# Unequal panel chunks in the last two column blocks, new slots for them, and the first rows' addition moved to GpSimd, in a graph layer of 5120 rows

### What does this kernel compute?

```python
# x: (5120, 64), adj: (5120, 5120), all fp32
e = concatenate([par_u[0]*par_u[1]*(diag_u[:,None]*x[:2048] @ W_u) + x[:2048],
                 par_i[0]*par_i[1]*(diag_i[:,None]*x[2048:] @ W_i) + x[2048:]])
h = adj @ (adj.T @ e)
mu, var = mean(h, -1), var(h, -1)
r = (h - mu) * rsqrt(var + 1e-5) * ln_gamma + ln_beta + x
out = layernorm(x + r)          # over the 64 columns of a row
```

### What does the change do?

The last two blocks cut their panels into chunks of 24 and 16 in place of 20 and 20 (`CUT`); in the other blocks they stay 20 and 20. The slots of those two blocks get the sizes of their chunks: block PREV's first eight go through three places in `turned` in place of four, and the later ones through other stretches of freed panels. The batches of the normalisation are 12, 12, 8 and 8 panels in place of 8, 12, 12 and 8. For batches 0 and 1 the addition `add_c` is done by GpSimd in place of VectorE. The product of the last chunk's first four slots stands ahead of both batches (before: two slots, batch 0, one slot, batch 1), and `LATE` has five and three slots of PREV in place of four and four. Near the start, y of block 0 is turned one transpose earlier and y of block 3 four transposes later, block 2's second `move_sums` stands ahead of block 3's `copy_y`, and the `multiply` calls of block 3 stand otherwise among the products of block 2. Six warming products at the start in place of eight, and two in place of four before the last batches.

```diff
@@ -34,7 +34,8 @@
     BATCH = 8
     NBATCH = NT // BATCH
     PA = NT // 2
-    PW = PA // 2 * Q
+    CUT = [PA] * (NB - 2) + [PA + SUP] * 2
+    PW = (PA + SUP) // 2 * Q
     GA = 2
     SLOT = GA * PA * Q
     SA = [w // (GA * Q) for w in WIDTH]
@@ -45,8 +46,8 @@
     R = 4
     LAST, PREV = NB - 1, NB - 2
     FREE = FIRST[PREV] + SA[PREV]
-    LATE = [(PREV, 8, 12), (LAST, 0, 8), (PREV, 12, 16), (LAST, 8, 16)]
-    NORM = [(0, 8), (8, 12), (20, 12), (32, 8)]
+    LATE = [(PREV, 8, 13), (LAST, 0, 8), (PREV, 13, 16), (LAST, 8, 16)]
+    NORM = [(0, 12), (12, 12), (24, 8), (32, 8)]
     NU = n_users // P
     UB = n_users // (P * SUP)
     assert D == 64 and PA % SUP == 0 and NU % BATCH == 0 and R <= SA[0] and SA[PREV] == SA[LAST] == 8 and PREV % 2 != LAST % 2
@@ -60,7 +61,7 @@
 
         ring = sb("ring", [P, 2 * NT * W])
         turned = sb("turned", [P, R * SLOT])
-        h_sums = sb("h_sums", [P, 2 * 4 * PW])
+        h_sums = sb("h_sums", [P, NT // 2 * P])
         h_new = [sb(f"h_new{i}", [P, PW]) for i in range(2)]
         x_all = sb("x_all", [P, NT * D])
         e_all = sb("e_all", [P, NT * D])
@@ -227,17 +228,35 @@
                     return n + k - k0
                 n += k1 - k0
 
-        def slot(n):
-            late = n - FREE
-            if 0 <= late < 8 or 12 <= late < 16:
-
-                at = HALF[PREV] * NT * W + late % 12 * SLOT
-                return ring[:, at:at + SLOT]
-            if late >= 16:
-
-                at = HALF[LAST] * NT * W + (late - 16) * SLOT
-                return ring[:, at:at + SLOT]
-            return turned[:, (n % R) * SLOT:(n % R + 1) * SLOT]
+        def chunk_of(b, k):
+
+            return (0, CUT[b]) if k < SA[b] else (CUT[b], NT - CUT[b])
+
+        def slot(b, k):
+            size = GA * chunk_of(b, k)[1] * Q
+            if b < PREV:
+                at = number(b, k) % R * SLOT
+            elif b == PREV and k < 8:
+                at = k % 3 * size
+            elif b == PREV:
+
+                at = (k - 8 if k < 13 else k - 11) * size
+                return first_panels(PREV)[:, at:at + size]
+            elif k < 4:
+
+                at = 5 * GA * (NT - CUT[PREV]) * Q + k * size
+                return first_panels(PREV)[:, at:at + size]
+            elif k < 7:
+                at = (k - 4) * size
+            elif k == 7:
+                return first_panels(PREV)[:, 0:size]
+            else:
+                at = (k - 8) * size
+                return first_panels(LAST)[:, at:at + size]
+            return turned[:, at:at + size]
+
+        def first_panels(b):
+            return ring[:, HALF[b] * NT * W:(HALF[b] * NT + CUT[b]) * W]
 
         def y_of(b, c, dh):
 
@@ -248,16 +267,21 @@
             by_part = y_rep[b % 2][:, 0:2 * WIDTH[b]].rearrange("p (c m h d) -> p c h m d", c=2, h=2, d=Q)
             return by_part[Q * g:Q * (g + 1), c, dh]
 
-        def sums_of(chunk, g):
-
-            return h_sums[:, 4 * PW * chunk:4 * PW * (chunk + 1)].rearrange("p (t g i) -> p g t i", g=4, i=Q)[:, g]
+        def sums_of(b, chunk, g):
+
+            t, n = chunk_of(b, chunk * SA[b])
+            return h_sums[:, t // 2 * P:(t + n) // 2 * P].rearrange("p (t g i) -> p g t i", g=4, i=Q)[:, g]
 
         def moved(b, chunk):
 
             return 8 * (b - 1) + 4 * chunk if b < LAST else 8 * (PREV - 1) + 4
 
         def sums_in(b, chunk, g):
-            return h_ps(b, chunk)[g][:, 0:PW].rearrange("p (t i) -> p t i", i=Q)
+            return h_ps(b, chunk)[g][:, 0:chunk_of(b, chunk * SA[b])[1] // 2 * Q].rearrange("p (t i) -> p t i", i=Q)
+
+        def sums_new(b, chunk, n):
+
+            return h_new[n % 2][:, 0:chunk_of(b, chunk * SA[b])[1] // 2 * Q].rearrange("p (t i) -> p t i", i=Q)
 
         def x_batch(k):
             return x_all[:, k * BATCH * D:(k + 1) * BATCH * D]
@@ -351,9 +375,9 @@
                     pool.wait_ge(h_moved, n + 1)
                     if b >= 2:
 
-                        pool.wait_ge(h_added, moved(b - 1, chunk) + g + 1)
-                    to = sums_of(chunk, g)
-                    nc.gpsimd.tensor_tensor(to, h_new[n % 2][:, :].rearrange("p (t i) -> p t i", i=Q), to,
+                        pool.wait_ge(h_added, moved(PREV, 0) if b == PREV else moved(b - 1, chunk) + g + 1)
+                    to = sums_of(b, chunk, g)
+                    nc.gpsimd.tensor_tensor(to, sums_new(b, chunk, n), to,
                                             ALU.add).then_inc(h_added, 1)
 
 
@@ -366,11 +390,18 @@
                 if 4 <= b < 4 + NBATCH:
                     center_c(b - 4)
 
+            def add_c(k):
+                pool.wait_ge(gz_ready[k], 1)
+                pool.wait_ge(c_ready, NBATCH)
+                nc.gpsimd.tensor_tensor(rows_of(x_all, k), rows_of(gz_all, k), rows_of(x_all, k), ALU.add).then_inc(z_ready[k], 1)
+
             def scale_z(k):
                 pool.wait_ge(rstd2_ready[k], 1)
                 z = by_panel(rows_of(x_all, k))
                 nc.gpsimd.tensor_tensor(z, z, on_rows(panels_of(rstd2, k)), ALU.mult).then_inc(out_ready[k], 1)
 
+            add_c(0)
+            add_c(1)
             scale_z(0)
             scale_z(1)
             scale_z(2)
@@ -409,13 +440,13 @@
                 act.wait_ge(t_used, number(b, SA[b] * (chunk + 1) - 1) + 1)
                 for g in range(4):
                     if b == 0:
-                        nc.scalar.copy(sums_of(chunk, g), sums_in(b, chunk, g)).then_inc(h_out, 1)
+                        nc.scalar.copy(sums_of(b, chunk, g), sums_in(b, chunk, g)).then_inc(h_out, 1)
                     else:
                         n = moved(b, chunk) + g
                         if n >= 2:
 
                             act.wait_ge(h_added, n - 1)
-                        nc.scalar.copy(h_new[n % 2][:, :].rearrange("p (t i) -> p t i", i=Q), sums_in(b, chunk, g)).then_inc(h_moved, 1)
+                        nc.scalar.copy(sums_new(b, chunk, n), sums_in(b, chunk, g)).then_inc(h_moved, 1)
 
             copy_y(0)
             move_sums(0, 0)
@@ -427,7 +458,11 @@
             copy_y(2, 0)
             move_sums(1, 1)
             copy_y(2, 1)
-            for b in range(2, NB):
+
+            move_sums(2, 0)
+            move_sums(2, 1)
+            copy_y(3)
+            for b in range(3, NB):
                 move_sums(b, 0)
                 if b < LAST:
                     copy_y(b + 1)
@@ -542,24 +577,30 @@
 
             def turn(b, k):
                 n = number(b, k)
-                chunk, at = k // SA[b], GA * Q * (k % SA[b])
+                at = GA * Q * (k % SA[b])
+                t, panels_n = chunk_of(b, k)
                 if at == 0:
-                    for s in range(NS // 2 * chunk, NS // 2 * (chunk + 1)):
+                    for s in range(t // SUP, (t + panels_n) // SUP):
                         landed(dve, b, s)
-                if n >= FREE + 16:
-
-                    dve.wait_ge(t_ready, FREE + 12)
-                elif n >= FREE + 12:
-                    dve.wait_ge(t_used, n - 12 + 1)
-                elif n >= FREE + 8:
+                if b == LAST and k >= 8:
+
+                    dve.wait_ge(t_ready, FREE + 13)
+                elif b == PREV and k >= 13:
+                    dve.wait_ge(t_used, FREE + k - 10)
+                elif b == LAST and k == 7:
+                    dve.wait_ge(t_used, FREE + 2)
+                elif b == LAST and k >= 4:
                     dve.wait_ge(t_used, FREE)
                 elif n >= FREE:
 
                     dve.wait_ge(t_ready, FREE)
+                elif b == PREV:
+
+                    dve.wait_ge(t_used, n - 2)
                 elif n >= R:
                     dve.wait_ge(t_used, n - R + 1)
-                of = panels(b)[:, PA * chunk:PA * (chunk + 1), at:at + GA * Q]
-                nc.vector.transpose(slot(n).rearrange("p (m t i) -> p t m i", i=Q, m=GA),
+                of = panels(b)[:, t:t + panels_n, at:at + GA * Q]
+                nc.vector.transpose(slot(b, k).rearrange("p (m t i) -> p t m i", i=Q, m=GA),
                                     of.rearrange("p t (m j) -> p t m j", j=Q)).then_inc(t_ready, 1)
 
             def turn_y(b):
@@ -603,12 +644,12 @@
                 nc.vector.reciprocal(panels_of(rstd, k), panels_of(sd, k)).then_inc(rstd_ready, 1)
 
 
-            y_after = {R: 0, FIRST[1] + R: 1, FIRST[2] + 2: 2}
+            y_after = {R - 1: 0, FIRST[1] + R: 1, FIRST[2] + 2: 2}
             for b in range(4, LAST):
                 y_after[FIRST[b - 1] + SA[b - 1] + R] = b
 
             y_after[FREE + 8] = LAST
-            y_after[FIRST[3]] = 3
+            y_after[FIRST[3] + R] = 3
             for b in range(NB):
                 for k in range(2 * SA[b] if b < PREV else SA[b] if b == PREV else 0):
                     if number(b, k) in y_after:
@@ -616,7 +657,7 @@
                     turn(b, k)
                     if (b, k) == (1, 3):
                         make_tail()
-                    if 3 <= b < 3 + NBATCH and k == SA[b] + 4:
```

(33 more changed lines are left out.)

### Where does the old version spend its time?

One profiled execution on the slowest core, in us unless ns is written; L12 is line 12 of the kernel. 1 busy time (PEld: TensorE's weight loads), 2 busy tenths in 40 slices (PEclk: granted clock), 3 DMA queues, 4 the chain that ended last, 5 costly groups with the idle time before them and its releaser, 6 DMA issues.

```text
span 397.6 us, 15194 instructions
## 1 busy us (share of the span) xinstructions
PE 383.9 (97%) x7054; PEld 254.8 (64%) x7054; DVE 268.7 (68%) x277; ACT 103.5 (26%) x255; POOL 85.9 (22%) x99
## 2 busy tenths in 40 slices
PE   8989999999999999999999999999999999999990
PEld 8867766566666656666665666556566666666770
DVE  4887552755638493856649394855758493999865
ACT  2121310401250260152017014301610260152232
POOL 2300030303059220304030330403040221302021
PEclk9999999999999999999999999999999999999995
DMA  7999999999992979989897988889788988300011
GB/s 232 350 348 355 385 387 385 386 386 386 380 379 73 346 247 320 302 277 316 287 325 234 358 275 299 283 279 329 277 304 275 340 266 304 108 3 3 3 68 66
DMA packets 61301, 108.63 MB, mean 273 GB/s; under 512 B 2220, under 2 KB 15149, under 8 KB 61239
## 3 DMA queue, kind: packets, MB, share of 16 engines
q1 hardware_dynamic: 60928, 107.52, 78.4%
q10 hardware_dynamic: 310, 0.15, 0.1%
HBM read 106.35 MB, written 1.31 MB: 271 GB/s over the span
## 4 chain that ended last, share of the span: by engine, by line
PE 79%; DVE 15%; issue 2%; ACT 2%; POOL 0%; DVEq 0%
PE psum L729 40%; PE psum L774 33%; DVE turned L562 10%; DVE ring L562 3%; PE psum L715 2%; ACT y_rep L405 1%; PE psum L791 1%; PE psum L809 1%; PE psum L799 1%; PE psum L705 1%; DVE stat L597 1%; POOL h_sums L356 0%; DVE turned L629 0%; DVE x_all L635 0%; DVE y_rep L639 0%
## 5 line engine op out<-in xcount | busy, mean ns | idle before, releaser
L562 DVE STREAM_TRANSPOSE turned<-ring 128x1280 f32<-128x1280 f32 x140 | 198.4, 1477 | 70.9 <-PE psum L774 70.9
L729 PE MATMUL psum<-ring,e_all 128*64 128x256 f32 (+1 forms) x1760 | 179.4, 361 | 1.4 <-DMA ring<-in_adj_dram 0.7
L774 PE MATMUL psum<-turned,y_rep 32*64 32x320 f32 x4480 | 160.7, 431 | 1.8 <-ACT y_rep L405 1.1
L729 PEld LDWEIGHTS psum<-ring,e_all 128*64 128x64 f32 x1760 | 119.3, 137 | 62.3 <-issue 12.3
L774 PEld LDWEIGHTS psum<-turned,y_rep 32*64 32x64 f32 x4480 | 98.0, 132 | 60.0 <-issue 8.1
L356 POOL TENSOR_TENSOR h_sums<-h_new,h_sums 128x320 f32<-128x320 f32 x72 | 60.3, 872 | 274.0 <-ACT h_new L418 274.0
L405 ACT COPY y_rep<-y_own 32x256 f32<-32x256 f32 (+1 forms) x152 | 59.5, 391 | 92.2 <-DVE y_own L572 90.4
L418 ACT COPY h_new<-psum 128x320 f32<-128x320 f32 x72 | 29.0, 428 | 156.9 <-PE psum L774 138.0
L572 DVE STREAM_TRANSPOSE y_own<-psum 128x256 f32<-128x256 f32 (+1 forms) x11 | 4.6, 418 | 41.8 <-PE psum L729 41.8
L562 DVE STREAM_TRANSPOSE ring<-ring 128x1280 f32<-128x1280 f32 x20 | 28.1, 1470 | 0.1
L774 PE MATMUL psum<-ring,y_rep 32*64 32x320 f32 x640 | 22.8, 430 | 0.1
(11 more groups left out here) (56 smaller groups left out, 83.8 us busy)
## 6 DMA issues: line engine op xcount, KB each, us to landing
ring<-in_adj_dram SPq DMA_DIRECT2D x90, 1024.0 KB, 7.3
ring<-in_adj_dram SPq DMA_DIRECT2D x20, 512.0 KB, 8.9
x_all<-in_x_dram SPq DMA_DIRECT2D x5, 256.0 KB, 4.8
out_dram<-x_all SPq DMA_DIRECT2D x2, 384.0 KB, 2.6
out_dram<-x_all SPq DMA_DIRECT2D x2, 256.0 KB, 2.5
ring<-in_constants_dram ACTq DMA_DIRECT2D x1, 96.0 KB, 3.2
ring<-in_weights_dram ACTq DMA_DIRECT2D x1, 32.0 KB, 3.0
ring<-in_weights_dram SPq DMA_DIRECT2D x1, 32.0 KB, 4.3
```

The source lines that it names most:

```text
L562: nc.vector.transpose(slot(n).rearrange("p (m t i) -> p t m i", i=Q, m=GA), of.rearrange("p t (m j) -> p t m j", j=Q)).then_inc(t_ready, 1)
L729: mm = pe.matmul(y_ps(b)[D * c:D * (c + 1), 0:cols], e_all[:, t * D:(t + 1) * D], panels(b)[:, t, cols * c:cols * (c + 1)], start=(t == 0) ...
L774: mm = pe.matmul(h_ps(b, chunk)[g][D * h:D * (h + 1), 0:PW], y_rep[b % 2][rows, m * D:(m + 1) * D], by_half[rows, i, h], start=(m == 0 and ...
```

### How fast was the old version?

| | before |
|---|---|
| time, median of 3 runs (lowest, highest) | 400.01 us (398.58, 400.62) |
| the profiled execution: its own time, its span | 399.43 us, 397.6 us |
| TensorE busy | 383.9 us, 97% |
| VectorE busy | 268.7 us, 68% |
| ScalarE busy / GpSimd busy | 103.5 us / 85.9 us |
| one transpose of a slot, 128x1280 (L562) | 1477 ns mean, 160 in all |
| one addition to `h_sums` by GpSimd, 128x320 (L356) | 872 ns mean, 72 in all |
| chain of waits that ended last | PE 79%, DVE 15%, issue 2%, ACT 2% |
| TensorE busy from 356 to 383 us / from 383 to 398 us | 27.00 of 27 us / 5.24 of 15 us |
| mean granted clock of TensorE, of full speed | 0.989 |

### What was expected?

It took TensorE, busy 97% of the span, as the bound; -1.7 + 0.5 - 2.0 + 0.9 + 2.1 = -0.2, and about 0.3 us more gained from a shorter wait for the last y, gave 399.5 us, range 397.4 to 401.4.

### Did it help?

| | before | changed |
|---|---|---|
| time, median of 8 runs (lowest, highest) | 399.25 us (397.73, 401.01) | 401.86 us (400.72, 403.16) |
| the profiled execution: its own time, its span | 399.43 us, 397.6 us | 402.71 us, 400.9 us |
| TensorE busy | 383.9 us | 383.4 us |
| VectorE / ScalarE / GpSimd busy | 268.7 / 103.5 / 85.9 us | 267.2 / 103.9 / 90.6 us |

What follows compares the result with a forecast made beforehand.

Steps and rivals of the forecast that it cites:

- the last y: Last two blocks: a shorter wait for the last y, about 0.3 us gained, added after the main sum.
- a way to 401.5 us: Strongest opposite case: loads hold up the start's gains, GpSimd's additions and three slots cost more; 401.5 us; slower given 0.16.
- the gain near the start: Up to block 3: less waiting for ScalarE's copies and less stall in block 2's first four products, 1.7 us gained.
- the larger slots: Last two blocks: three slots in place of four give VectorE less lead, adding 0.5 us of stalls.
- 2.1 us of waiting ahead of the last additions: Behind batch 1: 3.6 us of product against 5.64 before must hide a 5.8 us chain; about 2.1 us of waiting.
- the shorter tail: After the last product: 8 and 8 panels in place of 12 and 8, 2.0 us off, turning alone 1.58 to 1.14.
- an earlier turning of y of block 0: Near the start: should remove most of the 1.13 us that TensorE waits for ScalarE's copies; part of the 1.7 us.
- the new order around block 3: Should remove most of the stall in block 2's first four products, 5.53 us where 4.5 would do; part of 1.7 us.
- Turning and squaring batches 0 and 1 inside the products: Last two blocks: four more panels turned and squared inside the products, costing 0.9 us.

### Why was the prediction wrong?

The forecast was a time of 399.5 us, no change to speak of, between 397.4 and 401.4; measured were 401.86 us against 399.25 before, 0.6% slower. The profiled executions show where forecast and measurement part:

| stretch | forecast | measured |
|---|---|---|
| up to block 3's first product | -1.7 us | +0.5 |
| from there to block PREV's first product | 0 | -1.5 |
| last two blocks up to the spare products | +1.4 (0.5 + 0.9), and -0.3 for the last y | +1.3 |
| from the spare products to batch 2's turning | +2.1 | +2.05 |
| from that turning to the end | -2.0 | +0.9 |
| sum | -0.5 | +3.3 |

The stretch from batch 2's turning to the end went wrong most, by 2.9 us, and the one up to block 3's first product next, by 2.2. That the total is not further off is luck: a gain of 1.5 us that the forecast did not have stands against them. The forecast also named a way to 401.5 us, close to what was measured, and its causes were there in part: the loads took the gain near the start, GpSimd's addition took 1.82 us in place of 1.47, the larger slots lost 1.0 us in place of 0.5. But it had neither the clock nor the 1.5 us, so that its number fits is luck too.

**The main cause.** In the changed kernel TensorE stands idle for 2.8 us between its spare products (whose result nobody reads) and the turning of the last 16 panels, because the last additions wait for batch 1's chain, and at the end of that gap, at 386.4 us, its granted clock falls from 1.0 (2.4 GHz) to 0.5 (1.2 GHz). Everything that TensorE does after it, on the path that ends last, then runs slower: 1.99 us in place of 1.14 for turning 8 panels. The four groups of turning and squaring behind the gap take 1.99 + 1.71 + 2.06 + 1.71 = 7.5 us, against 1.13 + 0.95 + 1.14 + 0.95 = 4.2 at full clock, in the kernel with the gap filled. With nothing altered but nine more spare products in the gap, the clock stayed at 1.0 and the kernel took 398.96 us, 2.9 us less, level with the kernel before (ratio 0.999, interval 0.9974 to 1.0006). The Trainium skill, "TensorE: Matmul & The Clock Gate", in its Part 1 on the HAM clock gate, has the same two levels, 1.2 GHz when cold and 2.4 GHz when warm, and says that a kernel should leave no long idle gaps on TensorE; the trace agrees on both levels, with 1.00 and 0.50 of full speed.

**The wait was foreseen, and its size about right.** The forecast had 2.1 us of waiting ahead of the last additions, since only 3.7 us of product remain behind batch 1's squares in place of 5.6, while batch 1's chain is not shorter. Measured, the additions begin at 385.37 us in place of 382.66, 2.7 us later, of which 0.3 is the product's own later end: 2.4 us. The chain itself took 385.46 - 379.18 = 6.3 us, against 5.8 counted; GpSimd's addition is 1.82 us in place of the 0.96 of VectorE, where 1.47 had been taken from an in-place scaling of the same size. By the Trainium skill, "GPSIMD Engine Reference", section 3.1, a two-input fp32 addition is about twice as slow on GpSimd as on VectorE; here it is 1.82 / 0.96 = 1.9 times. With the last additions put ahead of the end of that chain the kernel took 398.19 us, 3.7 less than the changed one, so wait and clock together are worth at least that; this order is also 0.35% faster than the kernel before (ratio 0.9965, interval 0.9949 to 0.9982). With the addition on VectorE again it took 400.21 us: GpSimd is a part of the loss, but a gap of 2.0 us stayed, and the mean granted clock was at 0.981 to 0.986 in nine of its twelve executions.

**The step that failed** is the tail's price. The forecast took 2.0 us off for the shorter tail with matmul durations at full clock, and wrote in the same sum 2.1 us during which TensorE has nothing to do. It never asked what that idle time does to the clock, although the profile before showed the clock at 0.5 half a microsecond after TensorE had finished. At full clock the saving is real and even larger: from the first of the last additions to the end of the span it is 396.8 - 384.55 = 12.3 us with the gap filled, against 397.6 - 382.66 = 14.9 before, 2.7 us less. In the changed kernel it is 400.9 - 385.37 = 15.5 us. The lower clock takes back 3.3, read from one execution of each; by the medians with and without the gap filled it is 2.9.

**The gain near the start was not there.** This is the second step that failed. 1.7 us had been counted for an earlier turning of y of block 0 and the new order around block 3. The waits on ScalarE's copies did shrink, from 1.13 to 0.18 us, but TensorE waited for the loads instead, again and again, as these lines of the changed kernel's timeline show:

```profile
21.13 1.09 PE L768 MATMUL psum<-ring,e_all 128*64 128x128 f32 x16 [0.41 <-DMA ring<-in_adj_dram]
22.63 1.09 PE L768 MATMUL psum<-ring,e_all 128*64 128x128 f32 x16 [0.41 <-DMA ring<-in_adj_dram]
24.15 1.09 PE L768 MATMUL psum<-ring,e_all 128*64 128x128 f32 x16 [0.42 <-DMA ring<-in_adj_dram]
...
28.39 4.57 PE L814 MATMUL psum<-turned,y_rep 32*64 32x320 f32 x128 [0.18 <-ACT y_rep L436]
```

The first product begins at 28.39 us, before at 28.15: the loads set the pace there (352 GB/s from 20 to 40 us in both kernels). How much of the gain they take differs from one execution to the next: in the four further profiled kernels with the same start the first product begins at 27.28 to 27.90 us. The order around block 3 did gain, but half of what was counted: block 2's first four products take 5.05 us in place of 5.53, where 4.5 had been counted, and the stage behind its slots 4 to 7 begins 0.7 us earlier than before. But then block 2's last eight slots, now in one piece, lose 0.86 us in the middle of a slot:

```profile
95.37 6.16 PE L814 MATMUL psum<-turned,y_rep 32*64 32x320 f32 x173
...
102.39 3.44 PE L814 MATMUL psum<-turned,y_rep 32*64 32x320 f32 x83 [0.86 <-issue]
```

Every kernel with the new order has this stop after the same 173 records; the kernel before has none in its two pieces of four slots, but one of the same look, 0.66 us, among the `multiply` calls at 43 us. From slots 4 to 7's end to block 3's first product the new order takes 1.25 us more than before, 0.86 of it the stop, so the 0.7 us gained is more than lost. The cause of the stop is open: nothing that the profile shows released it, and no experiment was made on it. The 0.3 us counted for a shorter wait for the last y had no gap of TensorE behind it: before, TensorE was busy for 27.00 of the 27 us from 356 to 383 us, and only its weight loads waited for that copy, 0.7 us.

**A gain that the forecast missed.** The five reductions of the rows' means moved from the fifth transpose of the second chunk to the last, a line of the diff that the forecast passed over. Before, VectorE did them while TensorE was close behind on the slots, and TensorE's weight loads waited for transposes 11 times between 120 and 330 us, 6.1 us in total; changed, not once, and that stretch, from block 3's first product to block PREV's, is 1.5 us shorter (212.8 in place of 214.3 us). With the reductions alone put back the kernel took 404.49 us, 2.6 more, of which the stretch shows 1.9.

**Chunks and slots.** The products of PREV's first eight slots take 11.67 us in place of 8.87. By columns 8.87 x 1.2 = 10.6 were due; the other 1.0 us goes with weight loads that wait for transposes, where 0.5 for stalls had been counted. That the three places cause it was not tested. The products before and changed, and the wait between 332 and 346 us, which the kernel before has not:

```profile
333.49 8.87 PE L774 MATMUL psum<-turned,y_rep 32*64 32x320 f32 x256
```

```profile
332.48 11.67 PE L814 MATMUL psum<-turned,y_rep 32*64 32x384 f32 x256
```

```profile
PEld psum L814 <- DVE turned L603: 2.2, 3, 0.8
```

The columns come back with the chunks of 16 panels, as counted: 160 records of 20 panels took 5.64 us, 128 of 16 panels 3.71, that is 35 and 29 ns each. Turning and squaring batches 0 and 1 inside the products take 5.45 us in place of 4.64, 0.8 against 0.9 counted. After all that TensorE's product ends 0.3 us later than before. So the chunks are not what made the kernel slower; what they leave behind batch 1 is.

### What carries over to other kernels?

When work is moved from behind an engine's last product to ahead of it, compare the chain that must be hidden with the product that is left to hide it, and put the work that the end needs ahead of the rest in the in-order queues. Where a sum contains idle time of TensorE followed by more of its work, price that work at both clock levels, and give each a chance: here the length of the gap alone did not tell which one came, and one profiled execution did not tell it for the others. A few spare products into a buffer that nobody reads can be worth microseconds there. Read every moved line of a long diff against the waits before: here a small reduction put three transposes later was worth 2.6 us, more than the 1.7 counted for the steps near the start.

### What was unexpected of the hardware?

A gap of 2.0 us ahead of the last batches left TensorE's clock at 1.0 in the one execution that was profiled; gaps of 2.8 us let it fall to 0.5 in both executions that show one. Of the twelve executions with the gap of 2.0 us in their kernel, nine had a mean granted clock of 0.981 to 0.986, as the kernel with 2.8 us has it, and three of 0.993 or 0.994. Nor is the time from TensorE's last work to the fall the same everywhere: 2.9 us in the changed kernel and 2.6 with the means put back, both with more work to come, and behind the very last product 0.5 us in the kernel before, 1.4 with the gap filled, 2.2 with the addition on VectorE and 3.1 with the last additions first. At 0.5 the same 8 panels took 1.99 to 2.06 us to turn in place of 1.13 or 1.14, and the span grew by 3.3 us, though TensorE is busy for only 7.4 us of that tail.

A run of products stopped for 0.86 us in the middle of a slot, at the same record in all five profiles of kernels with the new order (0.88 us in one of them), without any release that the profile shows. A second stop of this kind, 0.3 to 0.6 us, stands at 213 or 214 us in all five, and none there in the kernel before.
